# One result, scatter-added as left and right column halves, in a mixture-of-experts layer

## The edit

The second result and its zeroing are gone, and so is the transfer that joined it. Every expert adds to `out`, seen as twice as many rows of 256 numbers. Each expert issues four transfers in place of two: both 128-row halves for the left columns, then both for the right ones. Left and right columns are a chain each: an expert waits for the same columns of the expert just before it. A new table, computed once by VectorE, holds the row numbers 2r and 2r + 1.

```diff
-        odd_out = nc.dram_tensor("odd_out", (ROWS, D), f32, kind="Internal").ap()
+        half_rows = sb("half_rows", [P, E * HALVES, 2], i32)
...
-            for at in range(0, ROWS, GT):
-                eng.dma_start(odd_out[at:at + GT].rearrange("(t p) d -> p t d", p=P), x2[:, :, :]).then_inc(rows_zeroed, 16)
...
             def scatter_add(e):
-                for h in range(HALVES):
-                    eng.wait_ge((e_y_a, e_y_v)[h], e + 1)
-                    if h == 0 and e >= 2:
-
-                        eng.wait_ge(e_added[e % 2], e // 2 * (HALVES * 16))
-                    apart(eng)
-                    eng.indirect_dma_start(
-                        (out, odd_out)[e % 2], bass.IndirectOffsetOnAxis(ap=table[:, e * HALVES + h, 0:1].bitcast(u32), axis=0),
-                        e_y[e % 2][:, h, :], None, bounds_check=ROWS - 1, oob_is_err=True,
-                        compute_op=ALU.add).then_inc(e_added[e % 2], 16)
+                for n in range(2):
+                    for h in range(HALVES):
+                        eng.wait_ge((e_y_a, e_y_v)[h], e + 1)
+                        if h == 0 and e:
+
+                            eng.wait_ge(e_added[n], e * (HALVES * 16))
+                        apart(eng)
+                        eng.indirect_dma_start(
+                            out.rearrange("r (n d) -> (r n) d", n=2),
+                            bass.IndirectOffsetOnAxis(ap=half_rows[:, e * HALVES + h, n:n + 1].bitcast(u32), axis=0),
+                            e_y[e % 2][:, h, n * (D // 2):(n + 1) * (D // 2)], None, bounds_check=2 * ROWS - 1, oob_is_err=True,
+                            compute_op=ALU.add).then_inc(e_added[n], 16)
...
             for n in range(2):
-                eng.wait_ge(e_added[n], 16 * HALVES * E // 2)
-
-            eng.dma_start(out[0:T], odd_out[0:T], accum_op=ALU.add, max_dma_last_dim=16 * D).then_inc(combined, 16)
-            eng.wait_ge(combined, 16)
+                eng.wait_ge(e_added[n], 16 * HALVES * E)
...
                 if e >= 2:
 
-                    eng.wait_ge(e_added[e % 2], e // 2 * (16 * HALVES))
+                    for n in range(2):
+                        eng.wait_ge(e_added[n], (e - 1) * (16 * HALVES))
                 eng.activation(e_y[e % 2][:, 0, :], banks[4][:, :], ACT.Copy,
                                scale=table[:, e * HALVES, 1:2].bitcast(f32)).then_inc(e_y_a, 1)
...
+            eng.wait_ge(table_in, 16)
+            for n in range(2):
+                eng.tensor_scalar(half_rows[:, :, n], table[:, :, 0], 2.0, float(n), ALU.mult, ALU.add).then_inc(half_rows_set, 1)
```

More of the change, by code:

```diff
@@ L309, in build @@
         e_down, e_y_a, e_y_v, e_added = sem("e_down"), sem("e_y_a"), sem("e_y_v"), [sem(f"e_added{n}") for n in range(2)]
-        combined = sem("combined")
+        half_rows_set = sem("half_rows_set")
         def bank(name):
@@ L480, in _ @@
                 eng.wait_ge(rows_stored, 32 * GROUPS)
-                eng.wait_ge(rows_zeroed, 32 + 16 * ROWS // GT)
+                eng.wait_ge(rows_zeroed, 32)
                 return
@@ L602, in _ @@
                 gather(e)
+            eng.wait_ge(half_rows_set, 2)
             for e in range(E):
```

## The program it belongs to

```python
top_w, top_i = jax.lax.top_k(probs, K)          # K = 8 of E = 64
...
xg = jnp.zeros((E * C + 1, d)).at[safe_loc].set(x2[tok])[:E * C]
xg = xg.reshape(E, C, d)                        # C = 256 rows per expert, d = 512
h = silu(einsum('ecd,edf->ecf', xg, w_gate)) * einsum('ecd,edf->ecf', xg, w_up)
y = einsum('ecf,efd->ecd', h, w_down).reshape(E * C, d)
y_tok = y[loc] * flat_w[:, None]
out = jnp.zeros((T, d)).at[tok].add(y_tok)
...
x = x + out
```

## Baseline

| what | value |
|---|---|
| median of three runs | 1736.7 us (1732.26 to 1737.34) |
| profiled execution | 1738.96 us, span 1737.2 us |
| TensorE busy over the span | 1542.8 us (89%) |
| GpSimd busy over the span | 583.6 us (34%) |
| between 1400 and 1600 us: TensorE busy, granted clock, DMA share | 200.00 of 200 us, 1.00, 1.01 |
| scatter-adds to `out` and `odd_out`, issue to landing, median | 7.3 and 7.4 us |
| the joining transfer, 4096 KB, issue to landing | 22.9 us |

### Its profile

How to read it: one execution, slowest core, us unless ns; L and a number is a source line. 1 busy time by engine, 2 the same in 40 slices (tenths; PEclk the granted TensorE clock), 3 DMA queues, 4 the chain that set the end, 5 groups by cost and what they waited for, 6 DMA issues and landing times. The chain is left out here.

```text
span 1737.2 us, 29439 instructions
## 1 busy us (share of the span) xinstructions
PE 1542.8 (89%) x11040; PEld 1311.1 (75%) x11040; DVE 1093.6 (63%) x2341; ACT 646.8 (37%) x1056; POOL 583.6 (34%) x475
## 2 busy tenths in 40 slices
PE   4888999989989989989989883599999999999991
PEld 3466776867867877867777682499999999999991
DVE  4447555664664655655556444388888888888870
ACT  2333341332133133233323201355555555555550
POOL 5010010500500500401403223555566665556641
PEclk8889999999999989999999895699999999999996
DMA  9216535445434534633543582599999999999976
GB/s 363 85 40 215 220 146 193 138 152 181 168 105 170 185 121 137 207 123 121 199 147 132 176 298 97 162 288 286 281 288 289 282 285 288 288 281 284 292 192 121
DMA packets 92101, 348.52 MB, mean 201 GB/s; under 512 B 14368, under 2 KB 15792, under 8 KB 71728
## 3 DMA queue, kind: packets, MB, share of 16 engines
q1 hardware_dynamic: 58656, 275.04, 44.9%
q0 software_dynamic: 33296, 71.46, 19.4%
HBM read 281.18 MB, written 69.47 MB: 202 GB/s over the span
## 5 line engine op out<-in xcount | busy, mean ns | idle before, releaser
L355 PE MATMUL bank<-e_xt_hi,e_gu_hi 128*128 128x256 f32 x1024 | 294.9, 288 | 1.6 <-DVE e_xt_lo L1423 1.6
L356 PE MATMUL bank<-e_xt_lo,e_gu_hi 128*128 128x256 f32 x1024 | 290.2, 283 | 0.0
L357 PE MATMUL bank<-e_xt_hi,e_gu_lo 128*128 128x256 f32 x1024 | 290.2, 283 | 0.0
L524 POOL TENSOR_TENSOR rstd<-var_e,const 128x2 f32<-128x2 f32 (+1 forms) x40 | 63.8, 1600 | 492.7 <-DVE var_e L1200 343.6
L561 POOL DMA_INDIRECT slots_d<-payload,slot_i x128 | 127.0, 992 | 271.8 <-DVE tok L1384 139.7
L355 PE MATMUL bank<-normed_hi,cring 128*128 128x256 f32 x704 | 207.8, 295 | 11.5 <-DMA cring<-cw_split 6.0
L356 PE MATMUL bank<-normed_lo,cring 128*128 128x256 f32 x704 | 203.1, 288 | 0.0
L357 PE MATMUL bank<-normed_hi,cring 128*128 128x256 f32 x704 | 202.6, 288 | 0.0
L355 PEld LDWEIGHTS bank<-e_xt_hi,e_gu_hi 128*128 128x128 f32 x1024 | 196.5, 192 | 1.8 <-issue 1.8
L356 PEld LDWEIGHTS bank<-e_xt_lo,e_gu_hi 128*128 128x128 f32 x1024 | 196.8, 192 | 0.0
L357 PEld LDWEIGHTS bank<-e_xt_hi,e_gu_lo 128*128 128x128 f32 x1024 | 196.8, 192 | 0.0
(11 more groups left out here) (189 smaller groups left out, 3152.6 us busy)
## 6 DMA issues: line engine op xcount, KB each, us to landing
cring<-cw_split SPq DMA_DIRECT2D x77, 1024.0 KB, 6.9
e_w<-in_ew SPq DMA_DIRECT2D x64, 1024.0 KB, 7.4
cring<-cw_split SPq DMA_DIRECT2D x77, 512.0 KB, 5.2
e_w<-in_ew SPq DMA_DIRECT2D x64, 512.0 KB, 6.8
cw_split<-cring SPq DMA_DIRECT2D x11, 1024.0 KB, 4.9
cw_raw<-in_cw SPq DMA_DIRECT2D x11, 512.0 KB, 7.0
cw_split<-cring SPq DMA_DIRECT2D x11, 512.0 KB, 3.6
out<-resid SPq DMA_DIRECT2D x9, 512.0 KB, 2.9
```

What stands on the lines that cost most here:

```text
L355: eng.matmul(out_, w_hi, m_hi, start=start, stop=False)
L356: eng.matmul(out_, w_hi, m_lo, start=False, stop=False)
L357: return eng.matmul(out_, w_lo, m_hi, start=False, stop=stop)
L524: eng.tensor_tensor(dst, src, c["neg_half"][:, 0:n], ALU.pow).then_inc(done, 1)
```

## Expected

GpSimd was to set the expert stage's pace at 10.26 us per expert: from 1131.9, 62 cycles less 8.3 us reach 1759.7; the last expert's issues and landing make 1770.7, less 2 us of zeroing 1768 us, range 1738 to 1786.

## Measured

New time over old: 1.0864, so slower.

The changed kernel took 1888.34 us (median of 4 runs, 1883.54 to 1891.5), the kernel before 1735.85 us beside it: a ratio of 1.0864, 95% interval 1.0842 to 1.0887. That is 152 us more, far outside the range of 1738 to 1786 us. The profiled execution had a span of 1889.7 us.

What follows compares the result with a forecast made beforehand.

Steps and rivals of the forecast that it cites:

- half the bytes, the same issue: GpSimd's scatter-adds in the expert stage: time goes by rows, so a half-width one keeps 1.57 us, 1.87 us with its gap.
- the cycle with four issues: GpSimd's cycle per expert: 9.24 - 3.02 + 0.30 + 2 x 1.87 = 10.26 us, past TensorE's 9.24.
- So I keep 1.57 us for a half-width one: Expert stage, GpSimd: each half-width scatter-add's issue was taken as 1.57 us, 1.87 us with its gap.
- the chains: Scatter-adds between experts: about 8.4 us allowed from an issue to its landing, so waits should seldom bind beyond that.
- the zeroing of the second result: At the kernel's start, off most of the path: its removal was estimated to save 2 us.
- the join: At the kernel's end, after the last scatter-add's landing at 1708.34: its removal takes 28.9 us off the end path.
- The strongest way to the other side: Expert stage: half-width scatter-add 1.3 us or less, TensorE keeps the pace, ending near 1713 us; chance of faster 0.15.

## Looking back

### Why the prediction was wrong, and what was right in it

**The main cause.** Splitting each scatter-add into two half-width ones doubled GpSimd's scatter-add issues, from 2 to 4 per expert, and an issue costs as much for half the bytes. GpSimd became the engine that sets the pace of the expert stage. Once it ran without a pause, 139 of its 376 issues began while VectorE subtracted rounded weights from weights (or, shorter, rounded hidden rows from hidden rows), with both sources in SBUF, the on-chip memory that the engines share. Such an issue waited for the subtraction's end (137 of the 139 did): 115.8 us in all. The whole difference of the two profiled executions, 1889.7 - 1737.2 = 152.5 us, can be laid out by the scatter-adds:

| part | us | how |
|---|---|---|
| two more issues per expert | +67.1 | first to last scatter-add: 647.3 us with four issues and without the waits behind VectorE, 580.2 us before |
| issues waiting behind VectorE | +109.4 | the same distance in the changed kernel, 756.7 us, less 647.3; neither has a gap between issues of over 0.31 us |
| after the last scatter-add's issue | -23.4 | 10.8 us to the end, 34.2 us before (the join) |
| before the first scatter-add | -0.5 | 1122.2 and 1122.8 us |

The 647.3 us are taken from one run of a kernel with four issues, two results and VectorE's two weight subtractions reading their second source from PSUM, TensorE's result memory (their results are then not the true remainders, at the same cost). The second row was also shown by itself: with only those subtractions reading PSUM, the changed kernel took 1797.7 in place of 1888.3 us, 91 us less, while the same edit in the kernel before changed nothing (ratio 0.9991, 0.9979 to 1.0003). The 91 us are about 19 less than the row because that faster kernel with one result runs into the landings of its own chains: from first to last scatter-add it takes 666.2 us, not 647.3. The looser wait does not help by itself: with four issues per expert and the second result and the join kept, the kernel took 1906.5 us in one run.

**Right: half the bytes, the same issue.** The prediction held that GpSimd's time for a scatter-add goes by rows, not bytes, and took 1.57 us for a half-width one. The shortest issue was 1540 ns at half width and 1538 ns at full width. That the bytes do not count is shown; every transfer here had 128 rows, so what more or fewer rows would cost is not.

**Right: the cycle with four issues.** It worked out 10.26 us per expert from two more issues of 1.87 us against 3.02 us of idle time. With nothing else in the way (four issues, two results, the weight subtractions reading PSUM) the cycle was 10.29 us. That kernel, join included, took 1810.9 us, where the prediction's sum for the changed kernel, 1770.7 us, plus 28.9 us for the join makes 1799.6.

**Wrong: "So I keep 1.57 us for a half-width one", for issues at any moment.** This is the step that failed. The prediction's sum takes 1.57 us for every half-width issue and has no term for a wait behind VectorE. The 1.57 us came from a kernel in which GpSimd waited for ScalarE's scaled rows in nearly every cycle, and its issues nearly always began outside the subtractions (10 of 248 began inside one, for 9.7 us). The prediction took that time over to a GpSimd that never waits. There 139 of 376 began inside one, and the 256 scatter-adds' mean was 1814 ns, the 128 gathers' 1464 ns. The prediction's 1770.7 us plus the 115.8 us of those waits is 1886.5; 1889.7 were measured. The traces of before held the warning: the longest scatter-add to the second result took 2550 ns where the median took 1604 ns, and the page lists a VectorE subtraction of 2292 ns per expert and gathers of 1120 ns in the mean, where undisturbed ones took 1040 to 1080 ns:

```profile
L1411 DVE TENSOR_TENSOR e_gu_lo<-e_w,e_gu_hi 128x2048 fp32r<-128x2048 f32 x64 | 146.7, 2292 | 37.8 <-ACT e_gu_hi L774 37.8
...
L579 POOL DMA_INDIRECT e_x<-z_rows,table x128 | 143.4, 1120 | 42.9 <-issue 42.9
```

The Trainium skill, "SBUF — State Buffer", section "Who interferes with whom", says that a VectorE instruction with two SBUF inputs contends with a GpSimd instruction that reads SBUF. By that rule, the trace agrees: the gather that started 2.16 us before the subtraction's end took 2.08 us longer, and with one operand from PSUM the stretching was gone. An indirect transfer takes its row numbers from a table in SBUF (`half_rows` or `table` in the code); that it is this read that waits is likely, but no run here shows it.

**Right only by accident: the chains.** A chain is the rule that an expert's adds to the left or right columns wait until the expert before has landed the same ones. The prediction allowed about 8.4 us from an issue to its landing and said that the chains would seldom bind. In the changed kernel no gap between issues was over 0.32 us, but at a cycle of about 12 us in place of 10.3. With the waits behind VectorE away, 21 gaps of over 0.5 us appeared, 26.7 us together. A waiting scatter-add started about 0.9 us after the landing, which leaves 7.5 of the 8.4 us, and the slowest landing took 9.4 us.

**Not measurable: the zeroing of the second result.** The prediction took 2 us off for it, from no row. The first scatter-add came 0.5 us earlier, but it moves by more than that from kernel to kernel (1118.4 to 1127.3 us over all that ran, with and without the zeroing), so nothing of it can be measured.

**Too large: the join.** The prediction took all 28.9 us from the last landing to the end of the span for the join, and let the changed kernel end with its last landing, 5.36 us after the last issue. That landing did come sooner, after 3.8 us, but another 7.0 us passed to the end of the span without any join; what fills them no run here shows. The time after the last issue shrank by 23.4 us in place of 28.8.

Removing the join with full-width issues kept, and each expert waiting for the one just before, took 1770.0 us against 1738.3. There the chain sets the pace: 2.38 us from an expert's first issue to its second, 6.69 us to the last landing and 0.92 us to the next expert's first issue make 9.99 us per expert in the mean, where the mean was 9.18 us before. No way of removing the join that was run here was faster than keeping it.

**The strongest way to the other side,** a half-width issue of 1.3 us or less and 1713 us, did not come; no issue took less than 1.54 us.

### What to carry to other kernels

An indirect transfer's issue cost GpSimd the same at half the bytes per row, so splitting one by columns doubles its cost on the engine that issues it. Before adding issues, compare the idle time in GpSimd's cycle with what they take (here 3.02 us, of which 0.30 us stay, against 3.74 us for the two more issues), and be warned that an engine which loses its last idle time also loses the timing that kept it clear of others. Then count which of its instructions would start inside VectorE instructions with two SBUF sources, and add the rest of those to the sum. A chain of read-modify-write transfers has a pace of its own: the issues in between, issue to landing, and the time from the landing to the next issue (0.9 us here). It has to be held against the stage's cycle, with landings read under load (6.7 us in that loop) and not from the quiet end (5.1 us there).

### What the runs showed of the hardware that was not expected

- An indirect transfer's issue that starts during a VectorE subtraction with two SBUF sources waits until it ends (2.29 us long: up to 2.08 us more). One that has started before it is not stretched (1.55 us), and VectorE's subtraction is not slowed either (1.23 us in both cases). In the changed kernel 75 issues were under way when one of the two weight subtractions began, the closest by 0.02 us, and none took over 0.12 us more than its plain time. Two that began within 0.02 us after the subtraction did were not stretched either.
- The same subtraction with one source in PSUM takes the same 2.29 us and delays no issue: in the changed kernel with that edit 151 issues began in one of the three kinds of subtraction, for 5.8 us together. In the changed kernel itself 34 issues began inside VectorE's subtraction for the gathered rows, which has one source in PSUM, and none took over 0.04 us more than its plain time.
- Half the bytes did not halve the landing of a scatter-add: 6.0 us in the median at a cycle near 10.3 us, where a full-width one took 7.3 us at 9.2 us. At the slower cycle of the changed kernel it was 5.0 us.
- A scatter-add that waits for a landing starts about 0.9 us after it (in 60 of 63 cases of the kernel with one full-width chain).
